# Block 0 reordered, and the own rows' maximum taken from a second reading in a two-layer graph kernel

**Profile.** One profiled execution on the slowest core, in us unless ns is written; L12 is line 12 of the kernel. 1 busy time (PEld: TensorE's weight loads), 2 busy tenths in 40 slices (PEclk: granted clock), 3 DMA queues, 4 the chain that ended last, 5 costly groups with the idle time before them and its releaser, 6 DMA issues.

```text
span 665.9 us, 9521 instructions; the slowest of 8 cores (658.4 to 665.9 us)
## 1 busy us (share of the span) xinstructions
PE 640.3 (96%) x3530; PEld 329.7 (50%) x3530; DVE 469.3 (70%) x831; ACT 357.7 (54%) x769; POOL 97.1 (15%) x123
## 2 busy tenths in 40 slices
PE   5998999599999999999999999989999999999998
PEld 2343444244444444444445765645555555555554
DVE  6997697467874534665454778879999897788141
ACT  5885995455587540454331557457576664654010
POOL 2454252123354410000000000000000000000000
PEclk8999999799999999999999999999999999999999
DMA  8996678789979810665453294001110000000001
GB/s 256 314 310 210 173 182 262 198 268 270 316 243 300 234 67 1 158 161 122 112 86 105 76 246 112 1 0 48 53 59 17 1 1 0 1 1 1 0 1 52
DMA packets 69567, 83.57 MB, mean 125 GB/s; under 512 B 30480, under 2 KB 37648, under 8 KB 69520
## 3 DMA queue, kind: packets, MB, share of 16 engines
q1 hardware_dynamic: 69520, 82.95, 43.7%
HBM read 75.27 MB, written 0.85 MB: 114 GB/s over the span
## 4 chain that ended last, share of the span: by engine, by line
PE 69%; DVE 12%; DMA 8%; ACT 6%; issue 4%; SPq 1%; POOL 0%; DVEq 0%; ACTq 0%; POOLq 0%
PE z_ps L1676 30%; PE z_ps L1509 24%; PE o_ps L1570 8%; DMA m_reg<-adjT_in 5%; PE o_ps L1779 4%; DVE bst L710 2%; ACT junk L1271 2%; DMA s_reg<-x_in 1%; DMA s_reg<-adjT_in 1%; PE z_ps L1779 1%; DVE h_reg L715 1%; DVE bst L854 1%; DVE m_reg L989 1%; ACT s_reg L1311 1%; ACT x_reg L1317 1%
## 5 line engine op out<-in xcount | busy, mean ns | idle before, releaser
L1676 PE MATMUL z_ps<-h_reg,x_reg 128*128 128x416 f16 x1248 | 222.0, 339 | 2.7 <-DVE s_reg L1029 1.8
L1676 PEld LDWEIGHTS z_ps<-h_reg,x_reg 128*128 128x128 f16 x1248 | 121.4, 98 | 99.9 <-issue 3.4
L1509 PE MATMUL z_ps<-x_reg,h_reg 128*128 128x512 fp8e4 x592 | 132.9, 382 | 8.2 <-DVE m_reg L822 7.1
L1509 PE MATMUL z_ps<-m_reg,h_reg 128*128 128x512 fp8e4 (+1 forms) x576 | 105.9, 340 | 2.8 <-POOL h_reg L685 1.7
L1509 PEld LDWEIGHTS z_ps<-x_reg,h_reg 128*128 128x128 f16 x592 | 57.8, 99 | 78.4 <-issue 9.3
L1509 PEld LDWEIGHTS z_ps<-m_reg,h_reg 128*128 128x128 f16 x576 | 54.7, 97 | 45.5 <-issue 4.3
L1373 ACT ACTIVATE h_reg<-m_reg 128x832 f16<-128x832 f32 x52 | 46.6, 896 | 48.7 <-PE z_ps L1676 37.0
L1364 ACT ACTIVATE m_reg<-o_ps,dot_junk 128x416 f32<-128x416 f32 x104 | 66.4, 690 | 11.6 <-DVE m_reg L1013 5.0
L1570 PE MATMUL o_ps<-m_reg 128*128 128x512 f16 x312 | 71.2, 379 | 0.7 <-DVE m_reg L822 0.7
L1509 PE MATMUL z_ps<-own_reg,h_reg 128*128 128x512 fp8e4 x288 | 65.3, 384 | 5.9 <-POOL h_reg L685 5.9
L995 DVE TENSOR_TENSOR h_reg<-m_reg,h_reg 128x832 f16<-128x832 f32 x52 | 52.9, 1018 | 13.0 <-ACT h_reg L1373 12.5
(11 more groups left out here) (199 smaller groups left out, 708.3 us busy)
## 6 DMA issues: line engine op xcount, KB each, us to landing
m_reg<-adjT_in SPq DMA_DIRECT2D x48, 512.0 KB, 9.7
s_reg<-adjT_in SPq DMA_DIRECT2D x30, 512.0 KB, 9.8
s_reg<-W_in SPq DMA_DIRECT2D x36, 256.0 KB, 8.8
s_reg<-x_in SPq DMA_DIRECT2D x26, 256.0 KB, 4.2
x_reg<-x_in SPq DMA_DIRECT2D x12, 512.0 KB, 14.0
h_reg<-adjT_in SPq DMA_DIRECT2D x10, 416.0 KB, 4.9
x_reg<-a_in SPq DMA_DIRECT2D x4, 512.0 KB, 6.6
m_reg<-adjT_in SPq DMA_DIRECT2D x7, 256.0 KB, 5.0
```

The source lines that it names most:

```text
L1509: mm = nc.tensor.matmul(z_ps[:, k, 0:width(n)], h0[:, 2 * p + u, s, k * P:(k + 1) * P], a_buf(g)[:, u, 0:width(n)], start=p == 0 and u == ...
L1676: mm = nc.tensor.matmul(z_ps[:, k, 0:OWN], h1[:, 2 * p + u, hs, k * P:(k + 1) * P], hl_ring[:, q % HL_RING, ps, u], start=q in starts and ...
```

**Timings so far.**

| | before |
| --- | --- |
| time, median of 3 runs | 667.59 us (667.12 to 667.85) |
| the profiled execution's own time | 667.66 us |
| span of its slowest core (core 2) | 665.9 us |
| spans of all cores | 658.4 to 665.9 us |
| TensorE busy | 640.3 us (96%) |
| VectorE busy | 469.3 us (70%) |
| ScalarE busy | 357.7 us (54%) |
| GpSimd busy | 97.1 us (15%) |
| TensorE busy in 0 to 20 / 20 to 40 / 40 to 60 / 60 to 80 us | 13.24 / 18.53 / 18.20 / 18.84 us |
| TensorE busy in 120 to 140 us, its granted clock there | 12.86 us, 0.83 |
| DMA share in 120 to 140 / 160 to 180 / 240 to 280 us | 0.92 / 0.99 / 0.17 |

**Task.**

```python
def _layernorm(x, axis=-1, eps=1e-5):
    m = jnp.mean(x, axis=axis, keepdims=True)
    v = jnp.var(x, axis=axis, keepdims=True)
    return (x - m) / jnp.sqrt(v + eps)

# layer 0: x (3327, 512), adj (3327, 3327) of zeros and ones, W (512, 512), b (512)
h = jnp.maximum(_layernorm(x), 0.0)
A = (adj != 0).astype(h.dtype)
x = x + A @ (h @ W + b) / jnp.sum(A, axis=0)[:, None]

# layer 1: W (512, 4*512), a (4, 1024, 1); adj is added to the scores as it is
h = jnp.maximum(_layernorm(x), 0.0)
ht = (h @ W).reshape(N, 4, 512).transpose(1, 0, 2)
src = jnp.einsum('hnd,hd->hn', ht, a[:, :512, 0])
dst = jnp.einsum('hnd,hd->hn', ht, a[:, 512:, 0])
e = leaky_relu(src[:, :, None] + dst[:, None, :], 0.01) + adj[None]
att = softmax(e, axis=-1)
x = x + jnp.einsum('hij,hjd->hid', att, ht).mean(axis=0)
```

**Patch.** In block 0: the warm-up runs 28 matmuls (20 before); the layer-norm groups and the order of statistics differ; the first three pairs are multiplied tile by tile, waiting for each tile's low half separately; ScalarE runs both tiles of a pair ahead of a group's root; the maximum of the first weight is turned and scaled one or two steps later, between pairs. In block 1: the own maximum is no longer taken, and the low halves of its end are put one step earlier, ahead of step 25's conversions. From step 56: thirteen loads read the own rows once more into a ring of two, and VectorE takes the maximum of them in steps 57 to 69. Its turning moves to steps 71 to 74, and the first three loads and subtractions of the attention's adjacency to steps 74 to 81 (58 to 66 before).

```diff
--- before.py
+++ after.py
@@ -52,19 +52,18 @@
...
 A_MAIN = 18
-OWN_MAX_TILE = 10
...
 XL_RING = 6
-WAKE = 20
+WAKE = 28
...
-GROUPS0 = [(0, 2), (2, 4), (4, 6), (6, 8), (8, 12), (12, 16), (16, 20), (20, 24), (24, NT)]
-STATS0 = [0, 4, 6, 10, 12, 14, 16, 18, 20, 22, 24, 26]
+GROUPS0 = [(0, 2), (2, 4), (4, 6), (6, 8), (8, 10), (10, 14), (14, 18), (18, 22), (22, NT)]
+STATS0 = [0, 4, 6, 8, 10, 14, 16, 18, 20, 22, 24, 26]
@@ -75,22 +74,25 @@
...
 W0_MAX_STEP = 11
-W0_STEP = PAIRS - 1
+W0_STEP = PAIRS + 1
+BY_TILE = 3
...
 W1_STEPS = [*range(19, 24), *range(27, 37), 40]
-A_STEPS = [W1_STEPS[0] - 3, W1_STEPS[0] - 1, W1_STEPS[KT - 1] + 2, W1_STEPS[2 * KT - 1] + 1]
+A_STEPS = [W1_STEPS[0] - 3, W1_STEPS[0] - 1, W1_STEPS[KT - 1] + 4, W1_STEPS[2 * KT - 1] + 1]
 W1_END = W1_STEPS[-1] + 1
-OWN_MAX_STEP = 24
+OWN_MAX_STEP = 71
+EARLY_LOW = 2 * PAIRS - 1
...
 EARLY_E = 3
-EARLY_E_LOAD = [58, 60, 62]
-EARLY_E_LESS = [61, 65, 66]
+EARLY_E_LOAD = [74, 75, 76]
+EARLY_E_LESS = [77, 78, 81]
+OWN_LOAD_STEP = 56
@@ -175,7 +177,6 @@
...
                    for t0, t1 in ((SPARE_TILE, SPARE_TILE + IT), (SPARE_TILE + 2 * IT, NT))]
-        own_max = x_reg[:, OWN_MAX_TILE * D:OWN_MAX_TILE * D + 2 * OWN].rearrange("p (u i) -> p u i", u=2)
@@ -200,6 +201,8 @@
...
         e_early = m_reg[:, o1:E_END].rearrange("p (t i) -> p t i", i=OWN)
+        own_ring = m_reg[:, o1:o1 + 4 * OWN].rearrange("p (r u i) -> p r u i", r=2, u=2)
+        own_max = m_reg[:, o1 + 4 * OWN:o1 + 6 * OWN].rearrange("p (u i) -> p u i", u=2)
@@ -386,6 +389,8 @@
...
         max_fold = sem("max_fold")
+        own_in = [sem(f"own_in{r}") for r in range(2)]
+        own_taken = sem("own_taken")
@@ -549,9 +554,17 @@
...
+                def load_own(p):
+                    if p == 0:
+                        sp.wait_ge(a_ready, STEPS)
+                    if p >= 2:
+                        sp.wait_ge(own_taken, p - 1)
+                    sp.dma_start(own_ring[:, p % 2], adj_t[:, 2 * p:2 * p + 2, OWN0:OWN0 + OWN]
+                                 ).then_inc(own_in[p % 2], 16)
...
                     if p < EARLY_E:
-                        sp.wait_ge(a_ready, STEPS)
+                        sp.wait_ge(own_turned, 1)
@@ -603,6 +616,8 @@
...
                                 load_x1(i)
+                    if OWN_LOAD_STEP <= s < OWN_LOAD_STEP + PAIRS:
+                        load_own(s - OWN_LOAD_STEP)
@@ -726,15 +741,19 @@
...
                         dve.wait_ge(a_pool, a_prev[g] + 1)
-                    own = adj_slot(g)[:, :, 0:OWN]
-                    if n == OWN_BLK and p == 0:
-                        link(dve, nc.vector.tensor_scalar(own_max, own, 1.0, None, ALU.mult))
-                    elif n == OWN_BLK:
-                        link(dve, nc.vector.tensor_tensor(own_max, own_max, own, ALU.max))
...
+                def take_max(p):
+                    dve.wait_ge(own_in[p % 2], 16 * (p // 2 + 1))
+                    if p == 0:
+                        nc.vector.tensor_scalar(own_max, own_ring[:, 0], 1.0, None, ALU.mult).then_inc(own_taken, 1)
+                    else:
+                        dve.wait_ge(own_taken, p)
+                        nc.vector.tensor_tensor(own_max, own_max, own_ring[:, p % 2], ALU.max).then_inc(own_taken, 1)
...
                 def fold_max():
+                    dve.wait_ge(own_taken, PAIRS)
@@ -829,9 +848,6 @@
...
                         dve.wait_ge(b0_sc, 1)
-                    if t == OWN_MAX_TILE:
-
-                        dve.wait_ge(max_all, 1)
@@ -895,6 +911,8 @@
...
                     dve.wait_ge(e_in[p], 16)
+                    if p == 0:
+                        dve.wait_ge(max_all, 1)
@@ -1040,10 +1058,10 @@
...
                         ln_scalars(dve, *GROUPS0[0], 0)
+                low0(0)
                 ln_variances(dve, *GROUPS0[1], STATS0[1])
-                low0(0)
+                convert(0)
                 ln_scalars(dve, *GROUPS0[1], 1)
-                convert(0)
@@ -1060,15 +1078,16 @@
...
                         w0_maximum()
-                    if s == W0_STEP:
-                        w0_row()
-                        w0_scale()
...
                     n, p = divmod(s, PAIRS)
-                    if p == 0:
+                    if p == 0 and s != EARLY_LOW + 1:
                         block_low(n - 1)
+                    if s == W0_STEP - 1:
+                        w0_row()
+                    if s == W0_STEP:
+                        w0_scale()
@@ -1093,15 +1112,16 @@
...
                     chunk = [c for c in range(W1_CHUNKS) if s == W1_STEPS[c]]
+                    if s == EARLY_LOW:
+
+                        block_low(n)
...
                         convert(g)
-                        if g == (OWN_BLK + 1) * PAIRS - 1:
-                            fold_max()
...
                                 w1_chunk(c)
-                    if s == PAIRS:
+                    if s == W0_STEP:
@@ -1112,6 +1132,10 @@
...
                                                 apply_absolute_value=True).then_inc(s_wmx, 1)
+                    if OWN_LOAD_STEP + 1 <= s < OWN_LOAD_STEP + 1 + PAIRS:
+                        take_max(s - OWN_LOAD_STEP - 1)
+                    if s == OWN_LOAD_STEP + PAIRS:
+                        fold_max()
@@ -1378,24 +1402,23 @@
...
                 relu0(1)
+                high0(1)
                 ln_root(act, *GROUPS0[1], 1)
-                high0(1)
...
                         high0(2 * s + 2)
+                        relu0(2 * s + 3)
+                        high0(2 * s + 3)
...
                             ln_root(act, *GROUPS0[c], c)
-                    if s < PAIRS - 1:
-                        relu0(2 * s + 3)
-                        high0(2 * s + 3)
...
                         block_high(n - 1)
-                    if s == PAIRS:
+                    if s == W0_STEP:
@@ -1426,7 +1449,7 @@
...
-                    if s == OWN_MAX_STEP + 5:
+                    if s == OWN_MAX_STEP + 3:
@@ -1512,6 +1535,18 @@
...
+                def first_pair(p):
+
+                    pe.wait_ge(a_ready, p + 1)
+                    for u in range(2):
+                        low0_done(pe, 2 * p + u)
+                        for k in range(KT):
+                            for s in range(2):
+                                mm = nc.tensor.matmul(z_ps[:, k, 0:BW], h0[:, 2 * p + u, s, k * P:(k + 1) * P],
+                                                      a_buf(p)[:, u, 0:BW], start=p == 0 and u == 0 and s == 0,
+                                                      stop=False)
+                    mm.then_inc(a_pe, 1)
@@ -1535,13 +1570,6 @@
...
                             mm.then_inc(g_bank, 1)
-                        if n == 0 and k == 1:
-                            pe.wait_ge(s_w0mx, 1)
-                            nc.tensor.transpose(o_ps[0:1, 2, 0:P], w0mx[:], ident[:]).then_inc(w0_turned, 1)
-                        if n == 0 and k == 2:
-                            pe.wait_ge(w0_one, 1)
-                            nc.tensor.matmul(o_ps[:, 2, P:P + 1], w0m[0:1, 0:1].broadcast_to((1, P)),
-                                             ident[0:1, 0:1], start=True, stop=True).then_inc(s_w0max, 1)
@@ -1591,6 +1619,7 @@
...
                     pe.wait_ge(max_fold, 1)
+                    pe.wait_ge(s_wsc, 1)
@@ -1622,10 +1651,19 @@
...
                     n, p = divmod(s, PAIRS)
-                    if p < PAIRS - 2:
+                    if s < BY_TILE:
+                        first_pair(p)
+                    elif p < PAIRS - 2:
...
                         sum_last(n)
+                    if s == W0_STEP - 2:
+                        pe.wait_ge(s_w0mx, 1)
+                        nc.tensor.transpose(o_ps[0:1, 2, 0:P], w0mx[:], ident[:]).then_inc(w0_turned, 1)
+                    if s == W0_STEP - 1:
+                        pe.wait_ge(w0_one, 1)
+                        nc.tensor.matmul(o_ps[:, 2, P:P + 1], w0m[0:1, 0:1].broadcast_to((1, P)),
+                                         ident[0:1, 0:1], start=True, stop=True).then_inc(s_w0max, 1)
@@ -1633,11 +1671,10 @@
...
                         own_turn()
-                    if s == OWN_MAX_STEP + 3:
+                    if s == OWN_MAX_STEP + 2:
...
                         pe.wait_ge(s_wmx, 2)
-                        pe.wait_ge(max_all, 1)
...

```

**Predicted.** TensorE, busy 640 of 666 us, was taken to bound the kernel, so only its waits or clock count. 8.8 - 2 + 1 - 1 - 0.5 = 6.3 us gained, 667.6 to 661.3 us, 8 in 10 between 657.5 and 667.

**After the run.** Slower: a run takes 2.9% more time than it did.

The changed kernel took 687.33 us (median of 4 runs, 686.66 to 687.51) against 667.59 us before (median of 3 runs, 667.12 to 667.85) on the same chip: ratio 1.0292, 95% interval 1.0276 to 1.0308, so 2.9% slower. The profiled execution took 687.29 us, its slowest core (core 6) 685.4 us.

A forecast was written before the change was run, and what follows sets the result against it.

The forecast's parts named there:

- Block 0 was to give 1 us: Start of block 1: TensorE's conversion wait of 1.08 us goes, 1 us gained; block 0 itself offers less than block 1's end.
- The first matmul of the block came earlier: Block 0: an earlier start only lengthens TensorE's 1.67 us wait near the block's end for the last low half.
- Block 5 was to lose 1 us: Start of block 5, where TensorE already waited 0.91 us for VectorE: the maxima moved to steps 57 to 69 cost 1 us.
- VectorE half busy and the DMA with room: Steps 57 to 69: room for twelve further maxima of about 1.03 us and a second reading of 13 x 416 KB.
- the strongest way to the other side: Own-row reads queue with the transposes: 13 steps each delay TensorE 1 us, 4 us go to the DMA; about 675 us.
- The wait of 7.1 us and the slow restart at the start of block 2: End of block 1: low halves moved ahead of the conversion remove the wait and 1.7 us of restart, 8.8 us gained.
- 2 us of these 8.8 us: Later steps after block 1's end: transfers stay and DMA engines are near full until about 190 us, 2 us given back.
- The three subtractions moved to steps 77 to 81: Steps 77 to 81: the three moved subtractions are charged 0.5 us.

**Why the prediction was wrong.**

The prediction was 661.3 us, 6.3 us faster; the kernel took 687.3 us, 19.7 us slower.

The main cause of the measured outcome is two new waits of in-order engines. The roots of block 0's layer norm were put directly ahead of the passes that need them, so that ScalarE waits 10.8 us more there. And the reads of own rows were put behind work of VectorE that in turn waits for them, so that VectorE waits 20.4 us for them and TensorE 12.65 us at the start of block 5. With the roots and groups put back the kernel took 675.7 us, with eleven of the thirteen reads left out 676.2 and 676.5 us, and with both 665.6 us: the whole loss of 19.7 us and 2 us more.

**Block 0 was to give 1 us.** This step failed by its sign: the block ends 11.2 us later. The 1 us itself was right: it was TensorE's wait of 1.08 us for a conversion at the start of block 1, and no core has it any more. What failed is that the moved roots, groups and statistics had no term in the sum, without a reason given. ScalarE makes the rows that TensorE waits for, with four passes of some 0.8 us per pair of tiles, one after the other every 0.7 us, in a step of 3.6 us, so it has little room. Its waits in the first 75 us grew from 10.8 to 21.6 us; six of the nine waits behind a root are of 2.03 us or more. With the roots alone moved back between the two tiles of a pair, the kernel took 677.6 us. The first matmul of the block came earlier (12.25 for 12.63 us), which was worth nothing at the end of the block, as the prediction said: with roots and groups put back the block ended at 63.44 us, where it had ended at 63.51 us.

**Block 5 was to lose 1 us.** This step had the place right, and failed in what it charged: TensorE waits 12.65 us there in place of 0.91 us, and its restart costs 1.5 us more. The prediction saw VectorE half busy and the DMA with room in this stretch. That the DMA has room holds: with a quarter of the bytes read the time was still 685.2 us. What had no term is that VectorE waits for the loads in program order (20.4 us in all), while each is issued from a queue that waits for VectorE. That each read waits in the queue behind such work is read from the timeline; no run moved the issues. The maxima with the two reads that were left cost more than 1 us at this place too: TensorE then waits 2.0 to 5.4 us, where it had waited 1.5 us at most. The prediction named that queue as the strongest way to the other side, at 1 us a step and 675 us in all. With block 0 as before and all thirteen reads in place the kernel took 675.7 us; that the two figures lie so close is luck, since the 675 us counted 13 us for a delay in every step and 4 us for late transfers, where the traces show one wait of TensorE, of 11.6 to 15.2 us over the cores of that kernel. Block 0's 11 us were in neither sum.

**The wait of 7.1 us and the slow restart at the start of block 2 were to go, and 2 us of these 8.8 us to be lost again later.** The wait did go, on every core. But 8.8 us was read from the slowest core of one execution; the other seven cores waited 1.75 to 4.66 us at this place. Here are two of them, before, core 4 and then core 1:

```profile
122.92 3.61 PE L1509 MATMUL z_ps<-x_reg,h_reg 128*128 128x512 fp8e4 x16 [1.75 <-DVE m_reg L822]
```

```profile
124.20 5.30 PE L1509 MATMUL z_ps<-x_reg,h_reg 128*128 128x512 fp8e4 x16 [2.94 <-DVE m_reg L822]
```

And on two of the eight cores a wait returns at the start of block 3: 2.40 us and a slow restart of 1.69 us on the slowest core after the change, 4.99 + 1.69 us on the slowest core with the early low halves alone put into the kernel before. That kernel took 666.0 against 667.5 us, 0.3% for the 1% that 8.8 - 2 = 6.8 us would be.

**The three subtractions moved to steps 77 to 81 were to cost 0.5 us.** No run isolates them. Behind the start of block 5 TensorE has one wait up to 460 us, at the end of the last block: 1.4 to 1.5 us on every core of every kernel with the change, and 0.6 to 0.7 us on every core of the two kernels without the moved subtractions. That is 0.9 us at most for them, and whether it is theirs stays open.

**What had no term and was small:** the turning of the own maximum moved from block 1 to a place behind block 5 and takes TensorE 1.0 us in either.

**What to carry to other kernels.**

Where engines run in program order, moving an instruction is priced by what stands behind it: ask of each new wait who is queued behind it, and whether its releaser waits in turn for this engine, in its own queue or another's. A producer that feeds TensorE with little room, as ScalarE here, needs work of its own between a value's request and its use. A wait on the slowest core of one profile can be far more than its removal gives (8.8 us against 1.5 us here); read the same place on every core first.

**What the runs showed of the hardware.**

Two of VectorE's operations of 4 elements per partition, 0.15 and 0.16 us when alone (in the kernel before, at 44.28 and 44.46 us), took 0.88 and 0.65 us in block 0 after the change. Each ended as the GpSimd operation that ran beside it did: 48.84 + 0.88 = 49.72 us against 48.55 + 1.15 = 49.70 us, and 49.76 + 0.65 = 50.41 us against 49.66 + 0.72 = 50.38 us. The Trainium skill, "SBUF — State Buffer", section "SBUF: two separate sides", says that the two engines share a port pair as an exclusive lock, held for a whole instruction; the trace agrees for these operations with two SBUF inputs. Of ScalarE's wait of 2.03 us at this place some 1.2 us is this (an estimate: 0.88 + 0.65 - 0.15 - 0.16 us), since GpSimd's low half now starts just as the root is made.

The thirteen loads' time to landing grew by much less than their size: 3.6 us for 104 KB, and 5.1 us for 416 KB (of 16 loads, the three of the attention's adjacency among them), as medians.

The length of a wait alone did not settle whether TensorE's granted clock fell. At the same place of block 0, after the change, core 6 waited 2.99 us and its next 16 matmuls took 5.30 us at a mean granted clock of 0.68, so in part at the lower of the two levels, 1.2 GHz in place of 2.4; core 7 waited 3.00 us and its next 16 took 3.61 us at 1.00. A wait of 2.01 us (core 3, both losses undone, start of block 5) was followed by 5.30 us at 0.68 too, and one of 3.86 us (core 0 after the change, block 0) by 32 matmuls in 7.07 us at 1.00.
